# Placing the rounding copies and rests of weights anew over three engines, with another load order, in a gated cross-attention and LoRA-FFN kernel

## The chip, the cores and the metric

One Trainium2 chip, all eight of its cores. Each core takes two of the sixteen batch entries and runs the whole block for them; the weights are the same on every core and each core loads its own copy. The cores don't talk to each other. The metric is the device time in microseconds of the slowest core.

## The reference

For each batch entry (256 tokens of width 256, 256 context rows of width 256), with 16 heads of 64 columns and an FFN of 1024 columns:

```
n   = layernorm(x)
q   = n @ Wq ;  k, v = context @ Wkv                       # 256 -> 1024 each
p   = softmax(clip(where(mask, q k^T / 8, -max), -5, 5))   # per head
x   = x + tanh(g_xattn) * ((p v) @ Wo + bo)
n   = layernorm(x)
e   = argmax(n @ gate_W^T + gate_b)                        # one of 8 experts per token
h   = relu(n @ wi_W^T + wi_b + (n @ lora_A[e]^T) @ lora_B[e]^T)
x   = x + tanh(g_ffn) * (h @ wo_W^T + wo_b)
```

All inputs and outputs are fp32. The kernel reaches fp32-like accuracy with TensorE's fp32r format: each operand is split into a rounded part (hi) and what the rounding left (lo, the rest), and each product is three matmuls, hi x hi, hi x lo and lo x hi.

## The kernel before

The work is cut into steps, written as `what batch.index`. Batch entries are 0 and 1. For each of four groups of four heads there is a step q and a step k (two 128-row blocks of the transposed projection, 12 matmuls of 256 columns), and there are four steps v (half of the columns, one block of 128 context rows each). For each of eight head pairs there is a step scores (24 matmuls), a step clip, a step probs (two exponentials, one written rounded and one in fp32, and their difference as the rest), a step apply (12 matmuls with v; the same matmuls also sum the probabilities), den (copies the sums) and norm (five VectorE instructions that invert the sums and multiply). Steps o (two pairs each) round the attention output and take its rest; wo multiplies it with Wo; x2 adds the residual. Then x2_stats, x2_norm, x2T (turned by TensorE), gateT and gate, choose (about a dozen small VectorE instructions for the expert), downT, up with add_lora (four steps), and y (two steps).

A weight piece passes four engines: SyncE issues its load (`w:wq 0.1` is the second piece of Wq), one engine copies it into fp32r (`hi:wq 0.1`), one subtracts that from the loaded piece (`lo:wq 0.1`), and TensorE waits for both, the rest only ahead of the third of its three matmul groups. wq and wk come in four pieces of 256 KB (512 columns on 128 partitions), wv, wo, wi and wf in two of 512 KB (1024 columns), the gate in one of 40 KB (80 columns), LoRA in two of 256 KB. In the same way a step q, k, v or xT is evacuated from PSUM by ScalarE (hi) and then by VectorE (lo); the rest also frees the PSUM bank. There are two banks for all projections, taken in turn by TensorE's order (`wait_bank`, line 349), so each projection waits for the rest of the one two before it.

Every engine runs its steps strictly in the order of a list written out by hand, or by a planner, at the top of the file: TENSOR_ORDER, SCALAR_ORDER, VECTOR_ORDER, GPSIMD_ORDER and SYNC_ORDER (lines 15 to 60). A step first waits for the semaphores of what it needs, and everything behind it on the engine stands with it; on SyncE a wait stands before all later loads. `fill` in TENSOR_ORDER is two matmuls on an identity that keep TensorE at work until data are there (line 619); eleven more stand at the start.

Places that the prediction speaks of: the rounding of weights is line 513 (ScalarE's `evac`), GpSimd's rests of weights are line 464, VectorE's are line 793 (its `sub`), GpSimd's rest of the context is line 474, of o line 470 and of probs line 489, the residual's bias is line 496 and x2_bias line 506. x_norm and x2_norm are line 811, clip line 903. SyncE's waits that matter are these:

```python
                    if b == 0:

                        wait_split(sp, "lora")
                    else:

                        wait(sp, xT_mm, b)
                        wait(sp, res_biased, b, -1)
```

They stand ahead of the loads residual 0.0 and residual 1.0. The load of x 1.0 waits for TensorE's xT 0.0, those of wi for all rests of wq, those of wf for all rests of wk, because they share buffers. VectorE's step up waits for the rest of its half of wf for the same reason (its output lies where the loaded piece was).

Of the kernel before, what the change touches and what calls it, by code (L numbers as in the profile page):

```python
# [1038 lines left out]
```

## Time and profile before

| what | value |
|---|---|
| time, median of 3 runs | 134.35 us (133.76 to 135.5) |
| time of the profiled execution | 134.26 us |
| span of its slowest core (core 5), first to last instruction | 132.5 us |
| spans of all cores | 131.8 to 132.5 us |
| mean granted TensorE clock, over the cores | 0.997 to 1.000 |
| busy: TensorE, VectorE, ScalarE, GpSimd | 123.5, 96.1, 85.0, 78.6 us |
| bytes moved by DMA | 9.39 MB |

The profile is of one execution, on its slowest core. The time of an execution is longer than the span by 1.76 us, which lie before the first and after the last instruction. A row of a timeline gives the start and the length of an instruction; successive instructions of one engine overlap a little, so a step's cost is read from start to start. In brackets stands the idle time of the engine before the instruction and whose work ended it. The matmuls' ends are modelled; several matmuls of one kind in a row are merged into one row with their count.

### The profile page before, as it was taken

What the parts mean: (1) busy time and instruction counts of PE and PEld (TensorE: products, weight loads), DVE (VectorE), ACT (ScalarE), POOL (GpSimd) and SP (SyncE); (2) the same over time, 40 slices, a digit from 0 to 9 for tenths busy, and PEclk for the clock granted to TensorE, in tenths of its full rate; (3) what the DMA queues carried; (4) which work ended last, traced back from release to release, by engine and by line L of the source; (5) the groups of instructions that cost most, each with busy time, mean ns of one, the idle gap of its engine ahead of it and who ended that gap; (6) DMA issues with size and microseconds to landing.
All of it is one profiled execution on the core that took longest, in us unless ns stands there. A gap on an engine that the chain in (4) does not pass through costs nothing.

```text
span 132.5 us, 2659 instructions; the slowest of 8 cores (131.8 to 132.5 us)
## 1 busy us (share of the span) xinstructions
PE 123.5 (93%) x1002; PEld 114.0 (86%) x1002; DVE 96.1 (73%) x208; ACT 85.0 (64%) x135; POOL 78.6 (59%) x65
## 2 busy tenths in 40 slices
...
PEclk9999999999999999999999999999999999999999
...
DMA packets 4332, 9.39 MB, mean 71 GB/s; under 512 B 608, under 2 KB 1120, under 8 KB 4320
## 3 DMA queue, kind: packets, MB, share of 16 engines
...
## 4 chain that ended last, share of the span: by engine, by line
PE 49%; ACT 15%; DVE 15%; POOL 7%; issue 6%; DMA 5%; SPq 1%; ACTq 0%; DVEq 0%; POOLq 0%
PE g_ps L678 7%; PE g_ps L784 7%; PE o_ps L661 6%; POOL probs_lo_part L489 5%; PE g_ps L707 5%; PE g_ps L693 5%; PE s_ps L641 5%; DMA x_in<-in_x 5%; PE s_ps L764 4%; PE g_ps L722 4%; ACT probs_hi_part L528 4%; ACT exp_s L529 4%; PE s_ps L722 4%; DVE o_raw L827 2%; DVE den_T L823 2%
## 5 line engine op out<-in xcount | busy, mean ns | idle before, releaser
L489 POOL TENSOR_TENSOR probs_lo_part<-exp_s,probs_hi_part 128x1024 fp32r<-128x1024 f32 x16 | 38.5, 2407 | 13.3 <-ACT exp_s L529 13.2
L903 DVE SCALAR_TENSOR_TENSOR exp_s<-s_ps,bound 128x1024 f32<-128x1024 f32 x16 | 19.5, 1217 | 1.0 <-PE o_ps L661 0.7
L528 ACT ACTIVATE probs_hi_part<-exp_s 128x1024 fp32r<-128x1024 f32 x16 | 16.9, 1053 | 1.5 <-DVE exp_s L903 1.4
L529 ACT ACTIVATE exp_s<-exp_s 128x1024 f32<-128x1024 f32 x16 | 16.7, 1046 | 0.0
L661 PE MATMUL o_ps<-probs_lo_part,v_hi 128*128 128x256 f32 x64 | 10.6, 289 | 0.5 <-POOL probs_lo_part L489 0.4
L470 POOL TENSOR_TENSOR oT_lo<-o_raw,oT_hi 128x512 fp32r<-128x512 f32 x8 | 10.4, 1303 | 0.9 <-ACT oT_hi L513 0.9
L661 PE MATMUL o_ps<-probs_hi_part,v_hi 128*128 128x256 f32 x64 | 10.7, 289 | 0.0
L661 PE MATMUL o_ps<-probs_hi_part,v_lo 128*128 128x256 f32 x64 | 10.2, 282 | 0.0
L661 PEld LDWEIGHTS o_ps<-probs_lo_part,v_hi 128*128 128x128 f32 x64 | 8.7, 191 | 1.1 <-POOL probs_lo_part L489 1.0
L661 PEld LDWEIGHTS o_ps<-probs_hi_part,v_hi 128*128 128x128 f32 x64 | 8.7, 188 | 0.6
L661 PEld LDWEIGHTS o_ps<-probs_hi_part,v_lo 128*128 128x128 f32 x64 | 8.8, 190 | 0.0
L535 ACT ACTIVATE o_raw<-o_ps 64x256 f32<-64x256 f32 x16 | 6.1, 382 | 3.3 <-PE o_ps L661 3.0
L513 ACT ACTIVATE oT_hi<-o_raw 128x512 fp32r<-128x512 f32 x8 | 5.0, 628 | 5.0 <-DVE o_raw L831 5.0
L784 PE MATMUL g_ps<-wf_hi,inter_hi 128*128 128x256 f32 x32 | 8.0, 287 | 0.1
L513 ACT ACTIVATE xT_hi<-g_ps 128x512 fp32r<-128x512 f32 x3 | 1.8, 594 | 9.7 <-PE g_ps L608 9.7
L797 DVE BATCH_NORM_STATS2 stats<-x_in 128x6 f32<-128x256 f32 x6 | 2.4, 418 | 7.7 <-DMA x_in<-in_x 7.7
L784 PE MATMUL g_ps<-wf_lo,inter_hi 128*128 128x256 f32 x32 | 7.8, 283 | 0.0
L641 PE MATMUL s_ps<-qT_hi,kT_hi 64*128 64x256 f32 x64 | 7.8, 311 | 0.0
L823 DVE STREAM_TRANSPOSE den_T<-o_raw 128x256 f32<-128x256 f32 x16 | 7.0, 437 | 1.0 <-ACT o_raw L536 0.9
L457 POOL TENSOR_TENSOR rstd<-var_eps,neg_half 128x2 f32<-128x2 f32 x4 | 2.8, 697 | 8.1 <-DVE var_eps L806 8.1
L464 POOL TENSOR_TENSOR wq_lo<-w_buf,wq_hi 128x512 fp32r<-128x512 f32 x2 | 3.0, 1524 | 7.6 <-ACT wq_hi L513 7.6
L827 DVE STREAM_TRANSPOSE o_raw<-den_inv 128x256 f32<-128x256 f32 x16 | 7.1, 446 | 0.5
...
## 6 DMA issues: line engine op xcount, KB each, us to landing
w_buf<-in_Wk SPq DMA_DIRECT2D x4, 256.0 KB, 5.7
w_buf<-in_Wq SPq DMA_DIRECT2D x4, 256.0 KB, 7.5
...
x_in<-in_x SPq DMA_DIRECT2D x3, 256.0 KB, 5.1
c_in<-in_ctxT SPq DMA_DIRECT2D x2, 256.0 KB, 5.8
```

Source lines behind the costliest of these rows:

```text
L470: pool.tensor_tensor(oT[1][:, 2 * k:2 * k + 2, :], o_raw[:, s:s + 2, :], as_f32(oT[0][:, 2 * k:2 * k + 2, :]), ALU.subtract).then_inc(o_lo, 1)
L489: pool.tensor_tensor(lo, exp_s[:, k % 2, heads, :, :], as_f32(hi), ALU.subtract) \
L528: act.activation(probs[0][:, k % 2, :, :, :], c, ACT.Exp, scale=SCALE).then_inc(exp_hi, 1)
L529: act.activation(c, c, ACT.Exp, scale=SCALE).then_inc(exp_done, 1)
L641: last = pe.matmul(s_ps[a][:, h, j, :], kT[kp][rows, slot, a, keys], qT[qp][rows, slot, a, :], start=j == 0 and n == 0, stop=j == JC - 1 a ...
L661: last = pe.matmul(o_ps[k % 2][:, h, :], v[vp][:, j, k, h:h + 2, :].rearrange("k a d -> k (a d)"), probs[pp][:, k % 2, h, j, :], start=n = ...
L678: last = pe.matmul(ps[:, T * a:T * a + T], wq[wp][:, c, cols], xT[xp][:, c, :], start=n == a == c == 0, stop=n == 2 and a == 1 and c == KC ...
L722: last = pe.matmul(ps[:, 0:D], oT[op][:, c, 128 * k:128 * k + 128], wo[wp][:, c, :], start=n == c == wp == 0, stop=n == 1 and c == NP - 1)
L784: last = pe.matmul(ps[:, 0:D], inter[ip][:, f, 128 * k:128 * k + 128], wf[wp][:, f, :], start=n == f == wp == 0, stop=n == 1 and f == FC - 1)
L823: dve.transpose(den_T[:, :], o_raw[:, slot, :]).then_inc(den_turned, 1)
L827: dve.transpose(o_raw[:, slot, :].rearrange("p (a b) -> p a b", b=32), den_inv[:, :, None].to_broadcast([128, T // 32, 32])).then_inc(inv_ ...
L903: last = dve.scalar_tensor_tensor(exp_s[:, k % 2, :, :, :].rearrange("p h j t -> p (h j) t"), s_ps[k % 2][:, :, :, :].rearrange("p h j t - ...
```

## The change

The five orders are replaced. TensorE's order differs by one fill ahead of k 0.0, by q 1.1 (now before scores 0.6 and 0.7) and by v 1.1 (now behind scores 1.0 and 1.1). SyncE loads in another order. The rounding of the gate goes from ScalarE to VectorE, its rest from VectorE to GpSimd; the rests of wq 0.1 and wk 0.3 go from VectorE to GpSimd, that of wq 0.3 from GpSimd to VectorE. tanh, the copies into fp32r, and the rests stand at other places of their engines' orders. (In the diff a fill's index is only a label: each fill is two matmuls.)

```diff
 TENSOR_ORDER = (
-    "fill 0.86, fill 0.85, k 0.0, fill 0.81, xT 0.0, k 0.1, q 0.0, v 0.0, scores 0.0, v 0.1, q 0.1, scores 0.1, "
-    "v 0.2, q 0.2, apply 0.0, k 0.2, v 0.3, scores 0.2, scores 0.3, apply 0.1, k 0.3, q 0.3, scores 0.4, "
-    "scores 0.5, xT 1.0, apply 0.2, k 1.0, q 1.0, apply 0.3, v 1.0, scores 0.6, scores 0.7, q 1.1, apply 0.4, "
-    "apply 0.5, k 1.1, v 1.1, scores 1.0, scores 1.1, apply 0.6, q 1.2, apply 0.7, v 1.2, scores 1.2, "
-    "scores 1.3, k 1.2, k 1.3, apply 1.0, q 1.3, apply 1.1, wo 0.0, wo 0.1, apply 1.2, scores 1.4, scores 1.5, "
-    "apply 1.3, x2T 0.0, v 1.3, gateT 0.0, scores 1.6, gate 0.0, scores 1.7, apply 1.4, downT 0.0, up 0.0, "
-    "apply 1.5, add_lora 0.0, up 0.1, add_lora 0.1, apply 1.6, up 0.2, apply 1.7, add_lora 0.2, up 0.3, "
-    "add_lora 0.3, wo 1.0, wo 1.1, y 0.0, x2T 1.0, y 0.1, gateT 1.0, up 1.0, gate 1.0, up 1.1, up 1.2, "
-    "downT 1.0, up 1.3, add_lora 1.0, add_lora 1.1, add_lora 1.2, add_lora 1.3, y 1.0, y 1.1")
+    "fill 0.172, k 0.0, fill 0.173, xT 0.0, k 0.1, q 0.0, v 0.0, scores 0.0, v 0.1, q 0.1, scores 0.1, v 0.2, "
+    "q 0.2, apply 0.0, k 0.2, v 0.3, scores 0.2, scores 0.3, apply 0.1, k 0.3, q 0.3, scores 0.4, scores 0.5, "
+    "xT 1.0, apply 0.2, k 1.0, q 1.0, apply 0.3, v 1.0, q 1.1, scores 0.6, scores 0.7, apply 0.4, apply 0.5, "
+    "k 1.1, scores 1.0, scores 1.1, v 1.1, apply 0.6, q 1.2, apply 0.7, v 1.2, scores 1.2, scores 1.3, k 1.2, "
+    "k 1.3, apply 1.0, q 1.3, apply 1.1, wo 0.0, wo 0.1, apply 1.2, scores 1.4, scores 1.5, apply 1.3, x2T 0.0, "
+    "v 1.3, gateT 0.0, scores 1.6, gate 0.0, scores 1.7, apply 1.4, downT 0.0, up 0.0, apply 1.5, add_lora 0.0, "
+    "up 0.1, add_lora 0.1, apply 1.6, up 0.2, apply 1.7, add_lora 0.2, up 0.3, add_lora 0.3, wo 1.0, wo 1.1, "
+    "y 0.0, x2T 1.0, y 0.1, gateT 1.0, up 1.0, gate 1.0, up 1.1, up 1.2, downT 1.0, up 1.3, add_lora 1.0, "
+    "add_lora 1.1, add_lora 1.2, add_lora 1.3, y 1.0, y 1.1")
 
 SCALAR_ORDER = (
-    "hi:wk 0.0, ctx 0.0, hi:wq 0.0, k 0.0, hi:wk 0.1, xT 0.0, hi:wv 0.0, k 0.1, q 0.0, hi:wq 0.1, v 0.0, "
-    "hi:wq 0.2, hi:wv 0.1, v 0.1, probs 0.0, q 0.1, hi:gate 0.0, hi:wq 0.3, hi:wk 0.2, v 0.2, hi:wk 0.3, q 0.2, "
-    "probs 0.1, k 0.2, den 0.0, v 0.3, hi:wo 0.0, hi:wo 0.1, probs 0.2, k 0.3, den 0.1, q 0.3, ctx 1.0, "
-    "probs 0.3, xT 1.0, hi:lora 0.1, den 0.2, k 1.0, tanh 0.0, o 0.0, q 1.0, probs 0.4, den 0.3, v 1.0, "
-    "probs 0.5, hi:wf 0.0, q 1.1, o 0.1, den 0.4, hi:wi 0.0, probs 0.6, k 1.1, den 0.5, probs 0.7, v 1.1, "
-    "hi:lora 0.0, den 0.6, hi:wi 0.1, probs 1.0, q 1.2, v 1.2, den 0.7, probs 1.1, k 1.2, o 0.2, o 0.3, k 1.3, "
-    "den 1.0, q 1.3, probs 1.2, den 1.1, probs 1.3, hi:wf 0.1, o 1.0, den 1.2, probs 1.4, x2T 0.0, den 1.3, "
-    "v 1.3, gateT 0.0, o 1.1, probs 1.5, den 1.4, downT 0.0, probs 1.6, den 1.5, up 0.0, probs 1.7, up 0.1, "
-    "den 1.6, den 1.7, up 0.2, o 1.2, up 0.3, o 1.3, x2T 1.0, gateT 1.0, downT 1.0, up 1.0, up 1.1, up 1.2, "
-    "up 1.3")
+    "hi:wk 0.0, ctx 0.0, hi:wk 0.1, k 0.0, hi:wq 0.0, xT 0.0, hi:wv 0.0, k 0.1, tanh 0.0, hi:wq 0.1, q 0.0, "
+    "v 0.0, hi:wq 0.2, hi:wv 0.1, v 0.1, probs 0.0, q 0.1, hi:wo 0.0, hi:wk 0.2, v 0.2, q 0.2, hi:wk 0.3, "
+    "probs 0.1, hi:wq 0.3, k 0.2, hi:wo 0.1, v 0.3, den 0.0, probs 0.2, den 0.1, k 0.3, ctx 1.0, probs 0.3, "
+    "q 0.3, xT 1.0, k 1.0, den 0.2, q 1.0, o 0.0, probs 0.4, den 0.3, probs 0.5, hi:wf 0.0, v 1.0, q 1.1, "
+    "den 0.4, o 0.1, probs 0.6, k 1.1, den 0.5, probs 0.7, hi:lora 0.1, v 1.1, hi:lora 0.0, den 0.6, q 1.2, "
+    "probs 1.0, v 1.2, probs 1.1, hi:wi 0.0, k 1.2, den 0.7, k 1.3, o 0.2, o 0.3, q 1.3, den 1.0, probs 1.2, "
+    "den 1.1, probs 1.3, o 1.0, den 1.2, hi:wi 0.1, probs 1.4, x2T 0.0, v 1.3, den 1.3, gateT 0.0, o 1.1, "
+    "probs 1.5, den 1.4, downT 0.0, probs 1.6, den 1.5, up 0.0, probs 1.7, den 1.6, up 0.1, o 1.2, hi:wf 0.1, "
+    "den 1.7, up 0.2, o 1.3, up 0.3, x2T 1.0, gateT 1.0, downT 1.0, up 1.0, up 1.1, up 1.2, up 1.3")
 
 VECTOR_ORDER = (
     "x_stats 0.0, x_stats 0.1, x_norm 0.0, k 0.0, lo:wk 0.1, xT 0.0, lo:wq 0.0, k 0.1, lo:wv 0.0, q 0.0, "
-    "lo:wq 0.1, bounds 0.0, v 0.0, clip 0.0, v 0.1, x_stats 1.0, lo:wv 0.1, q 0.1, clip 0.1, v 0.2, lo:wk 0.3, "
-    "q 0.2, x_stats 1.1, lo:gate 0.0, k 0.2, v 0.3, clip 0.2, x_norm 1.0, lo:wo 0.0, clip 0.3, k 0.3, norm 0.0, "
-    "q 0.3, norm 0.1, xT 1.0, clip 0.4, k 1.0, q 1.0, biases 0.0, clip 0.5, norm 0.2, norm 0.3, v 1.0, clip 0.6, "
-    "q 1.1, clip 0.7, norm 0.4, k 1.1, norm 0.5, v 1.1, clip 1.0, lo:lora 0.1, lo:lora 0.0, clip 1.1, q 1.2, "
-    "v 1.2, norm 0.6, norm 0.7, k 1.2, clip 1.2, k 1.3, q 1.3, clip 1.3, norm 1.0, x2 0.0, norm 1.1, "
-    "x2_stats 0.0, x2 0.1, x2_stats 0.1, clip 1.4, x2_norm 0.0, norm 1.2, x2T 0.0, clip 1.5, v 1.3, norm 1.3, "
-    "choose 0.0, clip 1.6, norm 1.4, clip 1.7, up 0.0, norm 1.5, up 0.1, norm 1.6, norm 1.7, up 0.2, x2 1.0, "
-    "up 0.3, x2_stats 1.0, x2 1.1, x2_stats 1.1, x2_norm 1.0, y 0.0, x2T 1.0, y 0.1, choose 1.0, up 1.0, up 1.1, "
-    "up 1.2, up 1.3, y 1.0, y 1.1")
+    "bounds 0.0, v 0.0, clip 0.0, v 0.1, lo:wv 0.1, q 0.1, x_stats 1.0, clip 0.1, v 0.2, x_stats 1.1, q 0.2, "
+    "x_norm 1.0, hi:gate 0.0, lo:wo 0.0, clip 0.2, k 0.2, v 0.3, lo:wq 0.3, clip 0.3, k 0.3, norm 0.0, q 0.3, "
+    "xT 1.0, norm 0.1, clip 0.4, k 1.0, biases 0.0, q 1.0, clip 0.5, norm 0.2, norm 0.3, v 1.0, clip 0.6, q 1.1, "
+    "clip 0.7, norm 0.4, k 1.1, norm 0.5, clip 1.0, v 1.1, lo:lora 0.1, lo:lora 0.0, clip 1.1, q 1.2, v 1.2, "
+    "norm 0.6, k 1.2, norm 0.7, k 1.3, clip 1.2, q 1.3, clip 1.3, norm 1.0, norm 1.1, x2 0.0, x2 0.1, "
+    "x2_stats 0.0, x2_stats 0.1, clip 1.4, x2_norm 0.0, norm 1.2, x2T 0.0, clip 1.5, v 1.3, norm 1.3, "
+    "choose 0.0, clip 1.6, norm 1.4, clip 1.7, up 0.0, norm 1.5, norm 1.6, up 0.1, norm 1.7, x2 1.0, "
+    "x2_stats 1.0, up 0.2, x2 1.1, x2_stats 1.1, up 0.3, x2_norm 1.0, y 0.0, x2T 1.0, y 0.1, choose 1.0, up 1.0, "
+    "up 1.1, up 1.2, up 1.3, y 1.0, y 1.1")
 
 GPSIMD_ORDER = (
-    "lo:wk 0.0, ctx 0.0, x_rstd 0.0, lo:wq 0.2, ones 0.0, probs 0.0, lo:wk 0.2, lo:wq 0.3, x_rstd 1.0, "
-    "probs 0.1, probs 0.2, lo:wo 0.1, ctx 1.0, probs 0.3, o 0.0, probs 0.4, probs 0.5, lo:wf 0.0, o 0.1, "
-    "probs 0.6, probs 0.7, probs 1.0, lo:wi 0.0, o 0.2, probs 1.1, residual 0.0, o 0.3, probs 1.2, probs 1.3, "
-    "x2_rstd 0.0, o 1.0, x2_bias 0.0, lo:wi 0.1, probs 1.4, probs 1.5, probs 1.6, o 1.1, probs 1.7, lo:wf 0.1, "
-    "o 1.2, o 1.3, residual 1.0, x2_rstd 1.0, x2_bias 1.0")
+    "lo:wk 0.0, ctx 0.0, x_rstd 0.0, lo:wq 0.1, ones 0.0, lo:wq 0.2, probs 0.0, lo:wk 0.2, x_rstd 1.0, "
+    "probs 0.1, lo:wk 0.3, lo:gate 0.0, probs 0.2, ctx 1.0, lo:wo 0.1, probs 0.3, o 0.0, probs 0.4, probs 0.5, "
+    "lo:wf 0.0, o 0.1, probs 0.6, probs 0.7, probs 1.0, probs 1.1, residual 0.0, o 0.2, lo:wi 0.0, o 0.3, "
+    "probs 1.2, probs 1.3, x2_rstd 0.0, x2_bias 0.0, o 1.0, probs 1.4, lo:wi 0.1, probs 1.5, o 1.1, probs 1.6, "
+    "probs 1.7, o 1.2, residual 1.0, o 1.3, lo:wf 0.1, x2_rstd 1.0, x2_bias 1.0")
 
 SYNC_ORDER = (
-    "w:wk 0.0, ctx 0.0, x 0.0, w:wq 0.0, w:wk 0.1, w:wv 0.0, w:wq 0.1, w:wq 0.2, smalls 0.0, w:wv 0.1, x 1.0, "
-    "w:wk 0.2, w:wk 0.3, w:wq 0.3, w:gate 0.0, w:wo 0.0, w:wo 0.1, ctx 1.0, w:wi 0.0, w:wi 0.1, w:wf 0.0, "
-    "lora 0.0, lora 0.1, residual 0.0, w:wf 0.1, residual 1.0, store 0.0, store 0.1, store 1.0, store 1.1")
+    "w:wk 0.0, ctx 0.0, x 0.0, w:wk 0.1, w:wq 0.0, w:wv 0.0, smalls 0.0, w:wq 0.1, w:gate 0.0, w:wq 0.2, "
+    "w:wv 0.1, w:wk 0.2, w:wo 0.0, w:wk 0.3, x 1.0, w:wo 0.1, lora 0.0, w:wq 0.3, ctx 1.0, w:wi 0.0, lora 0.1, "
+    "w:wf 0.0, residual 0.0, w:wi 0.1, residual 1.0, w:wf 0.1, store 0.0, store 0.1, store 1.0, store 1.1")
```

The semaphores of the rests of q, k, v and o become one for each step of a batch entry, so that steps on different engines could signal them in any order; apply therefore waits for both v steps of its half. VectorE and GpSimd get a branch that rounds a weight piece, and VectorE one for o's rest, which no order uses.

```diff
+        def events(name, n):
+            sems = [ctx.enter_context(nc.semaphore(f"{name}{i}")) for i in range(n)]
+            return sems
...
-        q_lo = event("q_lo", NG)
-        k_lo = event("k_lo", NG)
+        q_lo = events("q_lo", NG)
+        k_lo = events("k_lo", NG)
...
-        v_lo = event("v_lo", 4)
+        v_lo = events("v_lo", 4)
...
-        o_lo = event("o_lo", NG)
+        o_lo = events("o_lo", NG)
...
         def wait(eng, sem, b, k=0):
+            if isinstance(sem, list):
+                at = b * len(sem) + k
+                if at >= 0:
+                    eng.wait_ge(sem[at % len(sem)], at // len(sem) + 1)
+                return
...
                         if vp == LO:
-                            wait(pe, v_lo, b, 1 + 2 * (k // (NP // 2)))
+                            for j in range(JC):
+                                wait(pe, v_lo, b, j + 2 * (k // (NP // 2)))
...
+                elif what.startswith("hi:"):
+                    name = what[3:]
+                    _, _, buf, w = PIECES[name][k]
+                    wait_piece(dve, name, k)
+                    dve.tensor_copy(w[0], buf).then_inc(rounded[name][k], 1)
```

## Rows read from the trace of the kernel before

**Rows 1.** The page: busy time and share by engine; granted TensorE clock, in tenths.

```profile
PE 123.5 (93%) x1002; PEld 114.0 (86%) x1002; DVE 96.1 (73%) x208; ACT 85.0 (64%) x135; POOL 78.6 (59%) x65
...
PEclk9999999999999999999999999999999999999999
```

**Rows 2.** TensorE's waits: step <- whom: us in total, times, longest.

```profile
PE g_ps L749 <- DVE down_s L793: 1.2, 1, 1.2
...
PE g_ps L678 <- DVE kT_lo L793: 0.7, 1, 0.7
...
PE g_ps L736 <- DVE x2T_lo L793: 0.6, 1, 0.6
...
PE g_ps L608 <- DVE c_in L811: 0.4, 1, 0.4
```

**Rows 3.** The chain of waits: start us, us, what.

```profile
1.64 6.00 DMA x_in<-in_x
...
10.56 0.66 PE g_ps L608 x4
...
31.60 1.40 PE g_ps L693 x12
```

**Rows 4.** TensorE's timeline: start us, us, line, out<-in, count [idle before].

```profile
37.94 0.63 PE L693 MATMUL g_ps<-cT_hi,wk_hi 128*128 128x256 f32 x4
...
39.80 0.74 PE L678 MATMUL g_ps<-xT_hi,wq_hi 128*128 128x256 f32 x4
...
66.46 0.64 PE L661 MATMUL o_ps<-probs_lo_part,v_hi 128*128 128x256 f32 x4
...
67.77 0.73 PE L678 MATMUL g_ps<-xT_hi,wq_hi 128*128 128x256 f32 x4 [0.68 <-DVE kT_lo L793]
```

**Rows 5.** The timelines of GpSimd (one row) and VectorE (two).

```profile
37.70 1.29 POOL L474 TENSOR_TENSOR cT_lo<-c_in,cT_hi 128x512 fp32r<-128x512 f32 x1
...
39.05 0.69 DVE L793 TENSOR_TENSOR xT_lo<-g_ps,xT_hi 128x512 fp32r<-128x512 f32 x1
...
67.03 0.69 DVE L793 TENSOR_TENSOR kT_lo<-g_ps,kT_hi 128x512 fp32r<-128x512 f32 x1
```

**Rows 6.** GpSimd's timeline (two rows) and VectorE's: rests of 512-column pieces.

```profile
23.68 1.29 POOL L464 TENSOR_TENSOR wk_lo<-w_buf,wk_hi 128x512 fp32r<-128x512 f32 x1
...
24.93 1.75 POOL L464 TENSOR_TENSOR wq_lo<-w_buf,wq_hi 128x512 fp32r<-128x512 f32 x1
...
11.02 0.68 DVE L793 TENSOR_TENSOR wk_lo<-w_buf,wk_hi 128x512 fp32r<-128x512 f32 x1
...
24.02 1.50 DVE L793 TENSOR_TENSOR wk_lo<-w_buf,wk_hi 128x512 fp32r<-128x512 f32 x1
```

**Rows 7.** GpSimd's timeline (one row) and VectorE's: the two layer norms.

```profile
79.36 1.30 POOL L470 TENSOR_TENSOR oT_lo<-o_raw,oT_hi 128x512 fp32r<-128x512 f32 x1
...
9.77 0.74 DVE L811 TENSOR_SCALAR x_in<-x_in,moments,rstd 128x256 f32<-128x256 f32 x2 [0.81 <-POOL rstd L457]
...
80.13 1.01 DVE L811 TENSOR_SCALAR x2n<-x,moments,rstd 128x256 f32<-128x256 f32 x2
```

**Rows 8.** GpSimd's timeline (one row) and VectorE's, 99 to 107 us.

```profile
99.29 2.41 POOL L464 TENSOR_TENSOR wf_lo<-w_buf,wf_hi 128x1024 fp32r<-128x1024 f32 x1
...
106.37 0.48 DVE L951 SCALAR_TENSOR_TENSOR x_in<-s_ps,tgate,x_in 128x256 f32<-128x256 f32 x1 [2.61 <-POOL x_in L496]
```

**Rows 9.** DMA issues from 4.0 to 4.2 us; SyncE's timeline.

```profile
w_buf<-in_Wq SPq DMA_DIRECT2D x1, 256.0 KB, 8.7
...
60.09 0.33 SPq L413 DMA_DIRECT2D x<-in_x  x1
```

**Rows 10.** ScalarE's timeline (two rows) and VectorE's, around 13 and 40 us.

```profile
12.88 0.60 ACT L513 ACTIVATE kT_hi<-g_ps 128x512 fp32r<-128x512 f32 x1
...
40.32 0.20 ACT L524 ACTIVATE tgate<-rows_in 128x2 f32<-128x2 f32 x1
...
14.12 1.21 DVE L793 TENSOR_TENSOR wv_lo<-w_buf,wv_hi 128x1024 fp32r<-128x1024 f32 x1
```

More of the change, by code:

```diff
@@ L470, in _ @@
                     pool.tensor_tensor(oT[1][:, 2 * k:2 * k + 2, :], o_raw[:, s:s + 2, :],
-                                       as_f32(oT[0][:, 2 * k:2 * k + 2, :]), ALU.subtract).then_inc(o_lo, 1)
+                                       as_f32(oT[0][:, 2 * k:2 * k + 2, :]), ALU.subtract).then_inc(o_lo[k], 1)
+                elif what.startswith("hi:"):
+                    name = what[3:]
+                    _, _, buf, w = PIECES[name][k]
+                    wait_piece(pool, name, k)
+                    pool.tensor_copy(w[0], buf).then_inc(rounded[name][k], 1)
                 elif what == "ctx":
@@ L884, in _ @@
                         sub(w[1], buf, w[0], split[name][k])
+                elif what.startswith("hi:"):
+                    name = what[3:]
+                    _, _, buf, w = PIECES[name][k]
+                    wait_piece(dve, name, k)
+                    dve.tensor_copy(w[0], buf).then_inc(rounded[name][k], 1)
+                elif what == "o":
+                    wait(dve, wo_mm, b, -1)
+                    wait(dve, o_hi, b, k)
+                    s = 2 * (k % 2)
+                    sub(oT[1][:, 2 * k:2 * k + 2, :], o_raw[:, s:s + 2, :], oT[0][:, 2 * k:2 * k + 2, :], o_lo[k])
                 elif what == "biases":
```

6 lines of the change are left out of this document (3 added, 3 removed).

## The prediction, made before the changed kernel was run

> **What bounds the kernel now.** I read the page's busy shares first: TensorE works 93% of the span and its granted clock is full in every slice [rows 1]. So the end can move only by idle time of TensorE, or by the start of its first needed work. The list of TensorE's own waits says how much there is: 1.2 us before the second routing transpose, 0.7, 0.6 and 0.4 us at three other steps [rows 2]. The chain of waits gives the start: x takes 6.0 us to land, and the turning of x (xT 0.0) begins at 10.56 us; behind it a k step, undisturbed, is twelve matmuls in 1.40 us [rows 3]. Then TensorE's timeline, for stretches slower than that, and the timelines of VectorE and GpSimd, for who came late there. Against 132.5 us of span the removable pauses are under 4 us: this case is about one to three per cent.
>
> **The sum is made against the profiled execution**, 134.26 us (span 132.5, and 1.76 around it); the median of the three runs is 134.35, 0.09 above, which I let stand.
>
> **Loads.** SyncE's first three loads (wk 0.0, context, x) keep their places, so x still lands at 7.64 and xT 0.0 still begins at 10.56 [rows 3]: the removal of a warming fill ahead of k 0.0 gains nothing, since TensorE then waits for x anyway. ScalarE now rounds wk 0.1 where it rounded wq 0.0; both pieces have 256 KB and the same place in the queue. The small rows move ahead of wq 0.1. The load that stood in wq 0.1's new place (the eighth) took 8.7 us to land [rows 9]; with an issue each half microsecond that is about 12.7, and ScalarE wants it behind k 0.1's copy, which ends at 13.48 [rows 10]. Were it late, q 0.0's copy would stand behind it, and scores 0.0 would wait. x 1.0 now has three weight loads more ahead of it; its first reader (x_stats 1.0) also stands later. wi 0.1 is now queued on SyncE behind residual 0.0, which waits for the LoRA rests and goes at about 60 us [rows 9], and wf 0.1 behind residual 1.0, which waits for GpSimd's residual 0.0. A load takes under 9 us [rows 9], so wi 0.1 is there by 70 and wf 0.1 by 80; hi:wi 0.1 now stands just before the probs of x2_norm's time, 80 us [rows 7], and wf 0.1's rest was done at 99.29 [rows 8]. Ten microseconds of cover each, cost nothing. Were it gone, ScalarE would stand in hi:wi 0.1 with probs 1.4 behind it.
>
> **Rests and copies.** VectorE gives up lo:wq 0.1 and lo:wk 0.3 and takes lo:wq 0.3: one 0.68 us piece less net. GpSimd gains one piece of 1.29 us net [rows 6], and lo:gate. The gate's rounding goes from ScalarE to VectorE; no row shows that copy there, nor lo:gate on GpSimd: 80 columns, so above nothing and below one 512-column piece (0.68 and 1.29). I take a quarter of that; both fall in the first 33 us, with TensorE's work ahead of them. ScalarE loses only this; its other copies trade places.
>
> **Semaphores.** q_lo, k_lo, v_lo and o_lo become one semaphore per step. On TensorE this is one wait more in each of sixteen apply steps. Below: nothing (a k step with its waits runs at 1.40). Above: one instruction slot each, 0.47 us for four matmuls and four weight loads, so 0.06 each and 0.9 in all. I take nothing, as the waits were met long before.
>
> **The stalls, one by one.**
> k 1.0 begins at 37.94 and q 1.0 at 39.80 [rows 4]: 1.86 instead of 1.40. Late there are the context's rest on GpSimd (to 38.99) and xT's rest on VectorE (to 39.74) [rows 5]. In the new orders ScalarE rounds the context ahead of probs 0.3 and no longer stands in hi:lora between; GpSimd does ctx 1.0 ahead of lo:wo 0.1 (1024 columns, 2.41 us for such a rest [rows 8]), VectorE xT 1.0 ahead of norm 0.1, of five instructions. By my walk along the new orders both come 2 us earlier. Gain 0.45; next late there would be o's normalisation for apply 0.3, with about 0.8 us to spare.
> q 1.3: from the last group of apply 1.0 (66.46) to 67.77 pass 1.31 us instead of some 0.48, a stop of 0.83 [rows 4], for k 1.2's rest, which VectorE did at 67.03 [rows 5] after norm 0.6 and norm 0.7. Now norm 0.7 comes after it: k 1.2's rest is done about 2 us earlier. Gain 0.83. norm 0.7 ends about when it did, so o 0.3 and its rest come no earlier, while wo 0.0 does: margin about 0.5 us by my walk along GpSimd's new order (residual 0.0, o 0.2, lo:wi 0.0, o 0.3).
> gateT 0.0: TensorE waits for x2T's rest [rows 2], on VectorE behind clip 1.4, x2_norm and norm 1.2. The first part was held up: x2_norm's two instructions took 1.01 us, x_norm's two took 0.74 [rows 7], and oT's rest was on GpSimd until 80.66. Now GpSimd does x2_bias first, which must wait for x2_norm. Gain 0.27; the rest of the wait stays.
> x2T 1.0: 0.4 us [rows 2]. Ahead of it VectorE stood 2.61 us for GpSimd's residual [rows 8], which now comes before o 1.3; lo:wf 0.1 (2.41 us) falls from before o 1.2 to after o 1.3. up 0.2 on VectorE waits for it, and x2 1.1 behind that. o 1.3's rest ends at a time T which wo 1.0 needs too; wf's rest ends at T+2.4, up 0.2 at T+3.1, wo 1.1 at about T+3.2. It just fits, and up 0.3 falls under GpSimd's rstd. Gain 0.4, bounds 0 and 0.4.
> A loss: lo:wi 0.1 now follows probs 1.4, and ends some 0.3 us into choose 0.0, whose instructions with two SBUF inputs it may hold (next part). TensorE's 1.2 us wait [rows 2] hangs on choose. Loss 0.2, bounds 0 and 0.5.
> Sum: 0.45 + 0.83 + 0.27 + 0.4 - 0.2 = 1.75; 134.26 - 1.75 = **132.5 us**.
>
> **The held-up pairs.** A VectorE piece of 512 columns (wk_lo) took 0.68 us while GpSimd was idle, but 1.50 when GpSimd was subtracting such a piece; GpSimd's next piece then took 1.75 instead of 1.29 [rows 6]. VectorE stood until GpSimd's first had ended and GpSimd then stood for VectorE.
> The Trainium skill (SBUF — State Buffer, section "SBUF: two separate sides") says that the port pair shared by the two is an exclusive lock, which the later of the two waits for, here for VectorE instructions with two SBUF inputs against GpSimd instructions that read SBUF. The two durations of wk_lo agree with it.
> It speaks against one placement. lo:wq 0.1 on GpSimd now meets lo:wv 0.0 on VectorE, which starts at 14.12 [rows 10] and which v 0.0 waits for. ScalarE's copy of k 0.1 ends at 13.48; then come tanh (0.20) and the rounding of 512 columns (0.60, like the copy), which overlap their neighbours by about a tenth each: GpSimd starts between 14.1 and 14.3. So VectorE is probably first, by a tenth or less, and then GpSimd waits, with lo:wq 0.1 not needed before q 0.1, three steps later. If GpSimd is first, VectorE loses up to the 1.29 us of GpSimd's piece; I take 1.2, and TensorE as much. By that rule, and with GpSimd first, the sum is 134.26 - 0.55 = 133.7.
>
> **Rivals.**
> 1. *GpSimd takes the port first* (chance 0.17): 1.2 us at v 0.0, on the slowest core, and the time is 133.7. For it: a margin of a tenth of a microsecond on eight cores. Against: both start times hang on the same copy of k 0.1, so the order should be the same everywhere.
> 2. *The stalls re-form* (0.17). TensorE's order is nearly the old one, so a step 2 us early meets the next late producer: o 0.3's rest at wo 0.0, a probs rest at apply 0.6 (margin 0.3 by my walk). Half of the 1.95 comes back and the loss stays: 133.5, up to 134.2.
> 3. *More goes than counted* (0.10): also the rest of gateT's wait and part of choose's 1.2 us, if VectorE comes out ahead everywhere: another 0.9, 131.6 or less.
> 4. *The clock falls in the longer gap* (0.05), the other side. With a fill less, TensorE's pause before xT 0.0 grows by a fill's four matmuls. If the grant falls from 2.4 to 1.2 GHz there, each microsecond of TensorE time at the lower level costs half a microsecond: from 3.5 us of it on the 1.75 is gone, with 9 us the time is 137.0. Against: the clock line is 9 in all slices [rows 1], the one with the present pause too.
> That the change doesn't do what it says is no rival: orders are executed as written.
>
> **How the numbers follow.** Forecast 0.51, 132.5, own range 131.5 to 133.3. A difference under 2% (2.7 us, below 131.65 or above 137.0) can hardly be told from none; my case lies inside it. Faster by over 2%: rival 3 with a quarter of the forecast's lower part, 0.23. Slower by over 2%: the far end of rival 4, and unseen late loads, 0.05. The rest 0.72. The range takes in rivals 1 and 2 and half of 3: 131.2 to 134.3.
>
> **What would show it.** k 1.0 in 1.4 us; no wait for kT_lo at q 1.3; x2_norm 0.0 at 0.74; lo:wv 0.0 at 1.21 and lo:wq 0.1 stretched (else rival 1); VectorE not waiting for residual 1.0; the 1.2 us before the routing transpose still there. I would be wrong if TensorE waits anew for a weight piece in the first 35 us, or if a probs rest comes late in the second half.

## The result, and the profile after the change

The changed kernel took 133.94 us (median of 20 runs, 132.96 to 135.71), beside 135.24 us for the kernel before in the runs beside it; the ratio is 0.9923, 95% interval 0.9894 to 0.9952. The forecast was 132.5 on 134.35, a ratio of 0.986. The sign held, and about half of the gain came: 133.94 us lies inside the wide range that takes in the rivals (131.2 to 134.3) and above the forecast's own (131.5 to 133.3). The profiled execution took 134.47 us, its span 132.4.

The page of the changed kernel (as in [rows 1]):

```profile
span 132.4 us, 2667 instructions; the slowest of 8 cores (130.3 to 132.4 us)
...
PE 122.7 (93%) x998; PEld 113.8 (86%) x998; DVE 96.1 (73%) x207; ACT 85.0 (64%) x134; POOL 81.5 (62%) x67
...
PEclk9997799999999999999999999999999999999999
```

Two slices of the clock line are no longer at 9. The view of the cores, of the same execution:

```profile
core: us from the first to the last instruction, mean granted TensorE clock
core 0: 130.5 us, clock 0.999
core 1: 132.4 us, clock 0.987
...
core 3: 131.8 us, clock 0.984
...
core 7: 131.3 us, clock 1.000
```

The page shows the slowest core, and that is one of two whose granted clock fell. So two questions are to be kept apart: what the orders give on a core that is not hit, and what the clock takes where it falls. In all that follows a *fallen* core is one with a mean clock below 0.992, and spans are given for the others. Runs in which a whole die was slowed are left out throughout, and ratios and spans also leave out runs over 1.5% above the kernel's fastest, so that 0.9923 is not the quotient of the two medians.

First the core that was not hit. TensorE's waits on core 0 of the changed kernel (as in [rows 2]):

```profile
PE g_ps L764 <- DVE down_s L808: 1.3, 1, 1.3
...
PE g_ps L751 <- DVE x2T_lo L808: 0.5, 1, 0.5
PE g_ps L779 <- DVE inter_lo L992: 0.4, 1, 0.4
PE g_ps L622 <- DVE c_in L826: 0.4, 1, 0.4
PE g_ps L693 <- DVE qT_lo L808: 0.3, 1, 0.3
PE o_ps L676 <- issue: 0.2, 1, 0.2
```

The 0.7 us for kT_lo at q 1.3 is gone, and k 1.0 now runs from 37.97 to 39.37, in 1.40 us. Three waits are new: inter_lo (up 0.3), qT_lo (q 0.2) and o_ps (apply 0.2). Measured from group to group on TensorE they stop it for 0.54, 0.47 and 0.43 us.

What made q 0.2 late is on VectorE. Its timeline on core 0, and below it that of GpSimd:

```profile
13.27 1.22 DVE L808 TENSOR_TENSOR wv_lo<-w_buf,wv_hi 128x1024 fp32r<-128x1024 f32 x1
14.40 0.68 DVE L808 TENSOR_TENSOR qT_lo<-g_ps,qT_hi 128x512 fp32r<-128x512 f32 x1
15.00 2.57 DVE L920 TENSOR_SCALAR bound<-rows_in 128x4 f32<-128x4 uint8 x2
15.94 1.63 DVE L808 TENSOR_TENSOR v_lo<-g_ps,v_hi 128x512 fp32r<-128x512 f32 x1
17.60 1.22 DVE L929 SCALAR_TENSOR_TENSOR exp_s<-s_ps,bound 128x1024 f32<-128x1024 f32 x1
```

```profile
13.32 2.31 POOL L473 TENSOR_TENSOR wq_lo<-w_buf,wq_hi 128x512 fp32r<-128x512 f32 x1 [5.16 <-ACT wq_hi L527]
15.57 0.10 POOL L494 MEMSET down_s<- 128x4 f32 x1
...
15.69 0.95 POOL L496 MEMSET v_hi<- 128x1024 f32 x1
16.58 0.95 POOL L497 MEMSET v_lo<- 128x1024 f32 x1
17.49 1.28 POOL L473 TENSOR_TENSOR wq_lo<-w_buf,wq_hi 128x512 fp32r<-128x512 f32 x1
```

lo:wv 0.0 keeps its 1.22 us and GpSimd's lo:wq 0.1 is stretched to 2.31: VectorE was first, on all eight cores, as forecast. But the next VectorE step is bounds 0.0, two instructions of four columns that took 0.23 us in the kernel before, with the fills still 2 us away. Core 0 of the kernel before, VectorE and GpSimd:

```profile
16.49 0.23 DVE L894 TENSOR_SCALAR bound<-rows_in 128x4 f32<-128x4 uint8 x2
```

```profile
18.75 0.96 POOL L482 MEMSET v_hi<- 128x1024 f32 x1
```

Now the two last 2.57 us and end with the fills of ones 0.0, which write constants into buffers, at 17.57. v 0.0's rest and clip 0.0 end or start only then. The change had moved ones 0.0 from behind lo:wq 0.2 to ahead of it.

Now the core that was hit. TensorE on core 1, then its granted clock by stretches (us, busy time and count, granted clock, DMA share, GB/s):

```profile
10.57 0.66 PE L622 MATMUL g_ps<-ident,x_in 128*128 128x128 f32 x4 [2.12 <-DVE x_in L826]
11.17 1.01 PE L708 MATMUL g_ps<-cT_hi,wk_hi 128*128 128x256 f32 x4
...
13.69 1.05 PE L693 MATMUL g_ps<-xT_hi,wq_hi 128*128 128x256 f32 x4
```

```profile
11.00:12.00 1.00, 1.00 (x8) 0.72 0.92 274
12.00:13.00 1.00, 1.00 (x6) 0.50 1.18 329
13.00:14.00 1.00, 1.00 (x7) 0.50 0.90 293
...
15.00:16.00 1.00, 1.00 (x9) 1.00 1.00 340
```

After a pause of 2.12 us TensorE stands at the lower of its two levels, 1.2 GHz, for some 3.4 us; four matmuls take 0.85 instead of 0.47, and about 1.5 us are lost. Core 3 had 2.05 us of pause and the same fall; core 7 had 1.94 and none. In the trace of before the pauses at this place were 1.49 us at most.

### The profile page after: what moved, and what is told of

Its sections match the earlier page's. It is cut to its first block, busy times and chain, and to the rows that moved or that the text cites. A ratio compares the mean times of both kernels' runs of the same rounds, so it can differ in the third digit from the quotient of the medians.

```text
span 132.4 us, 2667 instructions; the slowest of 8 cores (130.3 to 132.4 us)
## 1 busy us (share of the span) xinstructions
PE 122.7 (93%) x998; PEld 113.8 (86%) x998; DVE 96.1 (73%) x207; ACT 85.0 (64%) x134; POOL 81.5 (62%) x67
## 4 chain that ended last, share of the span: by engine, by line
PE 53%; DVE 17%; POOL 11%; issue 6%; ACT 6%; DMA 5%; SPq 1%; DVEq 0%; POOLq 0%
PE o_ps L676 10%; PE g_ps L693 7%; PE g_ps L799 7%; PE g_ps L708 6%; POOL probs_lo_part L503 5%; PE s_ps L655 5%; DMA x_in<-in_x 5%; PE s_ps L737 4%; PE s_ps L779 4%; PE g_ps L722 4%; DVE exp_s L929 3%; POOL oT_lo L479 2%; POOL wi_lo L473 2%; DVE bound L920 2%; ACT probs_hi_part L542 2%
## 5 line engine op out<-in xcount | busy, mean ns | idle before, releaser
L503 POOL TENSOR_TENSOR probs_lo_part<-exp_s,probs_hi_part 128x1024 fp32r<-128x1024 f32 x16 | 39.2, 2452 | 10.9 <-ACT exp_s L543 10.9
L808 DVE TENSOR_TENSOR kT_lo<-g_ps,kT_hi 128x512 fp32r<-128x512 f32 x8 | 5.5, 688 | 2.2 <-ACT kT_hi L527 2.2
L527 ACT ACTIVATE kT_hi<-g_ps 128x512 fp32r<-128x512 f32 x8 | 4.7, 591 | 3.7 <-PE g_ps L708 3.6
```

The lines of the kernel that those rows point to most:

```text
L503: pool.tensor_tensor(lo, exp_s[:, k % 2, heads, :, :], as_f32(hi), ALU.subtract) \
L527: act.activation(out_, in_, func).then_inc(done, 1)
```

## The experiments

Theory A: the clock took the missing half. Theory B, later C: the missing half lies in new stops of TensorE, each to be priced by itself. The table has, for each kernel, the ratio to before (runs of before on the same chip, median 134.1 to 134.3 us; 135.24 in the first row, 135.07 for h1), the median span of the cores that are not fallen (131.7 to 131.8 in before, where its cores are listed), and the runs with a fallen core.

| run | ratio, 95% interval | median span | runs with a fallen core |
|---|---|---|---|
| the changed kernel, first time | 0.9923 [0.9894, 0.9952] | 130.8 | 13 of 20 |
| g1, the changed kernel again | 0.9931 [0.9900, 0.9962] | 130.5 | 3 of 12 |
| e1, a fill back | 0.9935 [0.9899, 0.9971] | 130.6 | 5 of 11 |
| e5, fills between | 0.9928 [0.9896, 0.9960] | 130.7 | 0 of 12 |
| e3, three places back | 0.9995 [0.9963, 1.0027] | 131.6 | 4 of 12 |
| f1, fills and ones 0.0 | 0.9864 [0.9822, 0.9906] | 130.2 | 0 of 6 |
| g2, ones 0.0 alone | 0.9872 [0.9842, 0.9901] | 130.0 | 0 of 5 |
| h1, bounds 0.0 early | 0.9876 [0.9843, 0.9908] | 129.95 | see below |
| f2, up 0.0 first | 1.0182 [1.0137, 1.0226] | 131.9 | 6 of 6 |
| e2, before without fills | 0.9999 [0.9965, 1.0033] | 131.5 | 4 of 12 |
| f3, before with more fills | 0.9999 [0.9968, 1.0030] | 132.1 | 0 of 12 |
| g3, before, k 1.2 first | 1.0019 [0.9992, 1.0047] | 132.1 | 1 of 10 |

**The clock: e1, e2, e5, f3.**

```diff
 e1, changed kernel, TENSOR_ORDER
-fill 0.172, k 0.0, fill 0.173, xT 0.0,
+fill 0.174, fill 0.172, k 0.0, fill 0.173, xT 0.0,
 e5, changed kernel, TENSOR_ORDER
-k 0.0, fill 0.173, xT 0.0,
+k 0.0, fill 0.173, fill 0.174, fill 0.175, fill 0.176, xT 0.0,
 e2, kernel before, TENSOR_ORDER
-fill 0.86, fill 0.85, k 0.0,
+k 0.0,
 f3, kernel before, TENSOR_ORDER
-k 0.0, fill 0.81, xT 0.0,
+k 0.0, fill 0.81, fill 0.174, fill 0.175, fill 0.176, xT 0.0,
```

> The changed kernel with one warming fill put back ahead of k 0.0, so that two stand there as before the change; nothing else differs. Theory A (the removed fill lets k 0.0 end about 0.45 us earlier while x comes no earlier, so TensorE's pause before xT 0.0 grows, to 2.05 and 2.12 us on the two cores where the granted clock then fell to 0.50, and on those cores some 1.5 us of the gain are given back): the longest pause before xT 0.0 falls to about 1.7 us, every core's granted clock is 0.995 or more, the slowest core's span falls from 132.4 to 131.3 us or less, and the time goes from 0.992 of the kernel before to 0.980 to 0.987 of it. Theory B (the missing part of the gain lies in new stops later on, before q 0.2, apply 0.2 and up 0.3, and at x2T 1.0, and the clock is of no account): those four stops and the ratio of 0.992 stay as they are, within 0.3%.

> The kernel before, without its two fills ahead of k 0.0; nothing else differs. In its own trace the pauses before xT 0.0 are 0.33 to 1.49 us and no core's granted clock falls; two fills are 0.9 us. Theory A: pauses grow to at most 2.3 us; where one passes some 2 us the granted clock falls to 0.50 for about 3.5 us behind it, on one to four of the eight cores, and that core's span grows by 1.3 to 1.7 us; the time is 1.005 to 1.012 of the kernel before. Theory B, and the step of the prediction that the removal costs nothing because TensorE then waits for x anyway: every core's clock stays at 0.995 or more and the ratio is 1.000 within 0.3%.

> The changed kernel with three more fills put between k 0.0 and xT 0.0, where TensorE waits for x (1.3 to 1.4 us of matmuls by the length of one fill, 0.45 us); k 0.0 stays early. Theory A: the pause before xT 0.0 falls below 1 us on all cores, no granted clock below 0.995, slowest span 131.3 us or less, ratio to the kernel before 0.980 to 0.987; on cores where x comes early (pause of 0.7 us or less) xT 0.0 is late by up to 1.3 us, but these are not the slowest ones, whose spans were 130.3 to 130.9. Theory B: the ratio stays at 0.992, or rises by up to 0.5% where the fills hold up xT 0.0.

> The kernel before with three more fills between k 0.0 and xT 0.0, nothing else: the same cure as e5, on the other kernel. In the runs of before on this chip a core with a granted clock of 0.985 to 0.987 stood in 8 of 33 and made 135.1 us of 134.0. Theory A' (the fall comes from the pause before xT 0.0 in both kernels, only more often after the change): no core below 0.99 in any run, median 133.9 to 134.1 us, ratio 0.995 to 1.000. Rival (the fall of before has another cause): a core below 0.99 in about a quarter of the runs as before, ratio 1.000 to 1.004.

The cause holds, the price does not. With fills in the pause no core fell in 30 runs (e5, f1, f3), while of the 71 runs of before beside all these kernels but h1, on three chips, 19 had a fallen core. In e2 core 1 paused longer still, and fell:

```profile
10.85 0.66 PE L608 MATMUL g_ps<-ident,x_in 128*128 128x128 f32 x4 [2.47 <-DVE x_in L811]
```

```profile
12.00:14.00 2.00, 2.00 (x11) 0.50 0.87 274
```

But e2's ratio is 0.9999, e1's falls did not go, and e5, free of falls, still has 0.9928. The kernel before falls too, in one run in four; a fall costs a run some 1.0 to 1.2 us in both kernels (134.2 against 133.0 in g1, 135.0 to 135.3 against 134.0 to 134.1 in the kernel before) and nearly cancels in the ratio where it is as frequent in both. On one chip it stood in 3 of 12 runs after (g1) and 4 of 20 before. That the change makes it more frequent is not shown; the first time it stood in 13 of 20 runs, but the clocks of the runs of before there are not known, and 14 of those 20 took 134.9 to 136.3 us, as runs with a fall do elsewhere. Theory A explains the profiled 134.47 us and not the ratio.

**Three places put back: e3.**

```diff
 GPSIMD_ORDER
-lo:wq 0.1, ones 0.0, lo:wq 0.2,
+lo:wq 0.1, lo:wq 0.2, ones 0.0,
 SCALAR_ORDER
-probs 0.2, den 0.1, k 0.3,
+probs 0.2, k 0.3, den 0.1,
 VECTOR_ORDER
-norm 1.5, norm 1.6, up 0.1,
+norm 1.5, up 0.1, norm 1.6,
```

> The changed kernel with three places put back as they stood before the change: the ones 0.0 fills behind lo:wq 0.2 on GpSimd, k 0.3 ahead of den 0.1 on ScalarE, up 0.1 ahead of norm 1.6 on VectorE. The clock's cause is left as it is. What TensorE's excess pauses in the changed kernel give: 0.47 us before q 0.2, 0.43 before apply 0.2, 0.56 before up 0.3. Theory B: bounds 0.0 on VectorE takes 0.9 us or less in place of 2.4 to 2.6 (the two fills of 0.95 us each no longer hold it), and the three pauses fall below 0.2 us each; the core that suffered no fall of the clock has a span 1.0 to 1.3 us shorter (about 129.5 to 130.0 us), the ratio goes to 0.981 to 0.986. Theory A: the pauses may go, but time returns at the next wait (up 0.3's to wo 1.0's, q 0.2's to the scores), under 0.4 us stays, the ratio is 0.989 to 0.992 and cores whose clock falls (0.984 to 0.987) are still there in most runs.

Theory B's numbers missed: the ratio went up to 0.9995. Its three pauses are gone, but TensorE's waits on core 1 show what stands in their place:

```profile
PE s_ps L737 <- ACT oT_hi L527: 0.7, 1, 0.7
PE g_ps L693 <- DVE qT_lo L808: 0.5, 1, 0.5
...
PE o_ps L676 <- issue: 0.3, 1, 0.3
PE g_ps L708 <- DVE qT_lo L808: 0.2, 1, 0.2
```

With k 0.3 ahead of den 0.1, VectorE waits 1.18 us for ScalarE at q 0.3, and stops of 0.32, 0.67 and 0.48 us open at k 1.0, q 1.1 and apply 0.5 for 0.43 saved. With up 0.1 ahead of norm 1.6, wo 1.0 stops 0.80 us for 0.56 saved. By these pauses the two placements of the change were worth having; neither was run alone. In the first 36 us nothing came in place of q 0.2's pause; so ones 0.0 was tried alone.

**ones 0.0 alone, and bounds 0.0 moved instead: f1, g1, g2, h1.** g1 is the changed kernel as it is. f1 is g2's edit with e5's.

```diff
 g2, GPSIMD_ORDER
-lo:wq 0.1, ones 0.0, lo:wq 0.2,
+lo:wq 0.1, lo:wq 0.2, ones 0.0,
 h1, VECTOR_ORDER
-lo:wq 0.0, k 0.1, lo:wv 0.0, q 0.0, bounds 0.0, v 0.0,
+lo:wq 0.0, bounds 0.0, k 0.1, lo:wv 0.0, q 0.0, v 0.0,
```

> The changed kernel with three fills between k 0.0 and xT 0.0 (as in e5) and with ones 0.0 back behind lo:wq 0.2 on GpSimd; of the three edits of e3 this is the one whose pause went and did not come back in its trace. Theory C (each edit counts by its own pause, and of the three of e3 the two others were worth having: k 0.3 ahead of den 0.1 opened 0.32 + 0.67 + 0.46 us of new pauses for 0.43 removed, up 0.1 ahead of norm 1.6 opened 0.80 for 0.56): the pause of 0.48 us before q 0.2 goes and none of over 0.15 us comes in its place before 60 us; cores' median span 130.2 to 130.4 against 130.7 with the fills alone; no fall of the clock; ratio 0.987 to 0.990. Theory B' (the time returns at the next wait, as with e3 as a whole): median span 130.6 or more, ratio 0.992 to 0.995.

> The changed kernel itself, on the same chip and against the same runs of before as the two beside it: how often does a core's granted clock fall in it, and what does an undisturbed core gain? Theory A' (the change makes the fall of the clock before xT 0.0 more frequent): a core at 0.984 to 0.987 in about half of the runs against a quarter to a third in the kernel before, the fallen core 1.1 to 1.5 us longer than the others. Theory C (the gain on undisturbed cores is itself too small: 0.43 at k 1.0, 0.83 at q 1.3, 0.10 at gateT 0.0 and 0.3 in the last 45 us, less 0.47 before q 0.2 and 0.43 before apply 0.2, which is 0.8): median span of undisturbed cores 130.8 us against 131.75 in before. Both may hold; ratio 0.990 to 0.995.

> The changed kernel with ones 0.0 behind lo:wq 0.2 on GpSimd and nothing else, without the three fills of f1. Theory C: bounds 0.0 on VectorE takes under 1 us in place of 2.4 to 2.6, the pause before q 0.2 is gone, undisturbed cores have a median span of 130.2 to 130.4 us, 0.45 to 0.55 less than the changed kernel beside it; falls of the clock are as frequent as in that kernel, so that the ratio is 0.987 to 0.991, and 132.6 us stands only in runs without a fall.

> The changed kernel with bounds 0.0 moved on VectorE from behind q 0.0's rest to a place behind lo:wq 0.0, some 3 us earlier, into a gap of 0.6 us in which VectorE waits for ScalarE's k 0.1 and GpSimd stands idle; ones 0.0 stays where the change put it. It asks whether the cost is that VectorE's small step stands still while GpSimd works (first lo:wq 0.1, then the two fills of 0.95 us), or something else that ones 0.0 ahead of lo:wq 0.2 does. Standing still: bounds 0.0 takes 0.2 to 0.3 us as in the kernel before, the pause before q 0.2 goes as in g2, undisturbed cores' median span is 129.9 to 130.2 us, ratio 0.985 to 0.990. Something else (v's buffers filled too early, or lo:wq 0.2 late): the pause of 0.47 us stays, span 130.5, ratio 0.991 to 0.994. Where the smalls come too late for it, bounds 0.0 waits for them and holds up k 0.1 and lo:wv 0.0 by as much.

Against g1 on the same chip, g2 took 0.5 us off the span (130.5 to 130.0), and the ratio went from 0.9931 to 0.9872. VectorE in g2, core 0, and GpSimd:

```profile
15.00 0.73 DVE L920 TENSOR_SCALAR bound<-rows_in 128x4 f32<-128x4 uint8 x2
15.94 0.69 DVE L808 TENSOR_TENSOR v_lo<-g_ps,v_hi 128x512 fp32r<-128x512 f32 x1 [0.21 <-ACT v_hi L527]
16.55 1.22 DVE L929 SCALAR_TENSOR_TENSOR exp_s<-s_ps,bound 128x1024 f32<-128x1024 f32 x1
...
19.05 1.22 DVE L808 TENSOR_TENSOR wv_lo<-w_buf,wv_hi 128x1024 fp32r<-128x1024 f32 x1
```

```profile
13.38 2.25 POOL L473 TENSOR_TENSOR wq_lo<-w_buf,wq_hi 128x512 fp32r<-128x512 f32 x1 [4.49 <-ACT wq_hi L527]
16.50 1.30 POOL L473 TENSOR_TENSOR wq_lo<-w_buf,wq_hi 128x512 fp32r<-128x512 f32 x1 [0.88 <-ACT wq_hi L527]
...
18.75 0.97 POOL L497 MEMSET v_lo<- 128x1024 f32 x1
```

bounds 0.0 waits only for what is left of lo:wq 0.1, and clip 0.0 starts at 16.55 instead of 17.60. h1 leaves the fills where the change put them and takes VectorE's step out of their way:

```profile
12.02 0.23 DVE L920 TENSOR_SCALAR bound<-rows_in 128x4 f32<-128x4 uint8 x2
```

0.23 us, as before the change, and the same gain as g2's. So it is this pair that costs, not the place of the fills in itself. The starts of TensorE's groups say the same: the least time on any core from xT 0.0 to apply 0.0 is 13.36 us in the kernel before, 13.92 in the changed kernel and in g1, 13.35 in g2 and 13.36 in h1. (On h1's chip most cores have a mean clock of 0.97 to 0.99, in both kernels. In h1's trace that is a stretch of 7 to 15 us, beginning between 20 and 24 us, in which 0.81 was granted; its spans are those of the cores at 0.992 and above, ten in all, and its count of falls says nothing.) f1 adds the fills and has the steadiest times, 132.46 to 133.24 us in six runs, but its ratio cannot be told from g2's; its span is 0.5 us below that of e5, which has the same fills (130.7 to 130.2). All three lie below the changed kernel's ratio, though f1's interval overlaps it and g2's touches it, and the medians on one chip are 132.48 us (g2), 133.04 (the changed kernel) and 134.12 (before).

**A pause that both kernels have: f2.** f1 with up 0.0 in the pause before the second routing transpose.

```diff
 TENSOR_ORDER
-apply 1.4, downT 0.0, up 0.0, apply 1.5,
+apply 1.4, up 0.0, downT 0.0, apply 1.5,
```

> f1 with up 0.0 moved ahead of downT 0.0 on TensorE, so that its ten to twelve matmuls (about 1.4 us) lie in the pause of 1.48 us in which TensorE waits for the expert choice on VectorE. This asks what a pause of before and after alike is worth, which the change made 0.18 us longer. If the pause is on the path: it falls to 0.1 to 0.3 us, span 129.0 to 129.3, ratio 0.977 to 0.981. If what follows then waits on VectorE's norm and GpSimd's rests of the probabilities instead (they run 2.4 us each on GpSimd and it is continuously busy there): new pauses of 0.5 to 1.3 us at apply 1.5 to apply 1.7 or wo 1.0, ratio 0.984 to 0.990.

Slower by 1.8%, where both expectations had a gain. TensorE on core 5, and its clock:

```profile
90.80 0.74 PE L676 MATMUL o_ps<-probs_lo_part,v_hi 128*128 128x256 f32 x4 [1.30 <-POOL probs_lo_part L503]
91.38 0.40 PE L787 MATMUL g_ps<-downT,lora_w 128*128 128x256 f32 x2
93.75 1.22 PE L779 MATMUL g_ps<-x2T_hi,wi_hi 128*128 128x256 f32 x4 [1.97 <-DVE inter_lo L992]
```

```profile
91.00:93.00 2.00, 0.78 (x6) 0.95 0.01 4
93.00:95.00 2.00, 1.25 (x6) 0.50 0.00 0
...
99.00:101.00 2.00, 2.00 (x17) 0.84 0.00 0
```

The pause of 1.48 us is gone. The next probs rest on GpSimd is late by 1.30, and then up 0.1 waits 1.97 for the rest of up 0.0: PSUM banks are dealt out in TensorE's order, so up 0.1 now gets up 0.0's bank. In that second pause or just behind it the clock falls on seven cores of the eight. Core 2, with the same pauses, kept 1.00 and a span of 131.9, which is still 1.7 us more than f1's: that is the price of the stops, and about 2.2 us more (134.1 on the fallen cores) that of the clock.

**Two terms of the sum, each alone on the kernel before: g3, f4.**

```diff
 g3, VECTOR_ORDER
-norm 0.6, norm 0.7, k 1.2, clip 1.2,
+norm 0.6, k 1.2, norm 0.7, clip 1.2,
 f4, GPSIMD_ORDER
-probs 1.7, lo:wf 0.1, o 1.2, o 1.3, residual 1.0,
+probs 1.7, o 1.2, residual 1.0, o 1.3, lo:wf 0.1,
```

> The kernel before with one part of the change alone, the prediction's largest term: on VectorE, k 1.2's rest ahead of norm 0.7 instead of behind it. If the term is right the stop of 0.83 us before the third pass of q 1.3 goes to 0.1 or less and undisturbed cores' median span falls by 0.7 to 0.85 us to 131.0, ratio 0.993 to 0.996. If the time is given back (o 0.3 is then 0.6 us later, and wo 0.0 and 0.1 wait for its rest): a pause of 0.4 to 0.6 us at wo 0.0 or wo 0.1, median span 131.5 or more, ratio 0.998 to 1.000.

> The kernel before with the change's order of the last GpSimd work alone: residual 1.0 and lo:wf 0.1 behind o 1.2, lo:wf 0.1 last but for the second layer norm. The prediction's term: x2 1.0 on VectorE no longer waits 2.61 us for residual 1.0, and x2T 1.0's pause of 0.59 us on TensorE falls by 0.4. Theory C: x2 1.1, not x2 1.0, ends the chain to x2T 1.0, and it waited 0.88 us for the matmuls of wo 1.1 already; x2T 1.0's pause stays at 0.5 to 0.6 us, and VectorE waits some 0.5 to 1 us for lo:wf 0.1 at up 0.2 or up 0.3 instead. The time stays within what one look can tell of 134.1 us.

g3: the stop of 0.83 us [rows 4] is gone and nothing is won. apply 1.1 stops 0.44 us for a probs rest, and xT's turn of layer two, x2T 0.0, which had 0.17 us, stops 0.89:

```profile
81.39 0.63 PE L608 MATMUL g_ps<-ident,x2n 128*128 128x128 f32 x4 [0.73 <-DVE x2n L811]
```

```profile
79.80 1.45 DVE L811 TENSOR_SCALAR x2n<-x,moments,rstd 128x256 f32<-128x256 f32 x2
```

x2_norm 0.0 stands beside o 1.0's rest on GpSimd and takes 1.45 us, where it took 1.01 in the kernel before [rows 7]. My expectation had named wo 0.0 as the place where it returns; that missed.

f4, one run, 135.82 us, span 134.0. VectorE in f4:

```profile
106.90 0.69 DVE L966 SCALAR_TENSOR_TENSOR inter_lo<-g_ps,inter_hi 128x512 fp32r<-128x512 f32 x1 [5.28 <-POOL wf_lo L464]
107.51 0.48 DVE L951 SCALAR_TENSOR_TENSOR x_in<-s_ps,tgate,x_in 128x256 f32<-128x256 f32 x1
```

The wait for the residual became one for lo:wf 0.1, and x2T 1.0's pause grew from 0.59 to 1.47 us. The direction was theory C's; that it would be worse by so much was in neither.

## Why the prediction was half right

**The sum on one chip.** In the runs of g1 the span of an undisturbed core fell from 131.7 to 130.5 us. With bounds 0.0 free (g2) it fell to 130.0, by 1.7 us: the forecast's 1.75. So the largest part of what was missing is one mechanism, 0.5 us. Another 0.2 us lies outside the span: the time around it has a median of 1.76 to 1.88 us in the kernel before and its variants, and of 1.96 to 2.01 in the changed kernel and its variants.

That 1.7 meets 1.75 is partly luck. Core 5 before and core 7 after both begin xT 0.0 at 10.56 us, and can be laid side by side. apply 0.0 begins at 23.96 and 24.50, k 1.0 at 37.94 and 38.82, x2T 0.0 at 81.28 and 80.37; the spans are 132.5 and 131.3. So 0.54 us was lost up to apply 0.0 (the share of bounds 0.0) and 0.34 up to k 1.0 (apply 0.2), where the sum had nothing. Between k 1.0 and x2T 0.0 1.79 us was won, where the sum had 0.45 + 0.83 = 1.28, and in the rest 0.25, where it had 0.47. With bounds 0.0 free, what came unforecast between k 1.0 and x2T 0.0 about makes up for apply 0.2 and for the terms that did not come.

**The step that failed** is "Rests and copies" with "The held-up pairs": the first counts only pieces that change engine and takes new places in an order at nothing, and the only early pair that the second weighs is lo:wv 0.0 with lo:wq 0.1. ones 0.0 was a moved GpSimd step as well, with two fills of 0.96 us in the trace of before, and bounds 0.0 became its neighbour in time. Priced by these rows, it would have been up to two fills, 1.9 us, held on VectorE; 0.5 us of it reached the end. The Trainium skill (SBUF — State Buffer, section "Who interferes with whom") says that copy, cast and tensor_scalar instructions can enter VectorE's two-port modes, where their operands meet certain conditions, and then contend with GpSimd, while an instruction with two SBUF inputs contends only with a GpSimd instruction that reads SBUF. The trace agrees: bounds 0.0 (a TENSOR_SCALAR with one SBUF input) stood 2.0 us beside the fills, though in which mode it ran no row shows, and lo:wv 0.1 (two inputs) kept its 1.22 us beside them in g2. I had applied the rule's second half, and not looked for VectorE instructions of the first kind.

**The terms.**
- k 1.0: 1.40 us, gain 0.45. Right.
- q 1.3: the stop of 0.83 is gone. Right in place, wrong as a term: alone it gives back all (g3). By the traces it counts here because x2_norm 0.0, its next late step, came free in the same change (0.73 us, and no stop at x2T 0.0).
- gateT 0.0: x2_norm 0.0 took 0.73 us, as forecast; TensorE's pause fell only from 0.73 to 0.64, 0.09 instead of 0.27. TensorE came earlier too, which may be why.
- x2T 1.0: 0.4 forecast, 0.05 came (0.59 to 0.54). The wrong step is that VectorE's stand for the residual [rows 8] ended the chain. x2 1.1 ends it, and that waits for the matmuls of wo 1.1. VectorE in the changed kernel, core 0:

```profile
105.77 0.69 DVE L992 SCALAR_TENSOR_TENSOR inter_lo<-g_ps,inter_hi 128x512 fp32r<-128x512 f32 x1 [0.92 <-POOL wf_lo L473]
106.77 0.48 DVE L977 SCALAR_TENSOR_TENSOR x_in<-s_ps,tgate,x_in 128x256 f32<-128x256 f32 x1 [0.31 <-PE s_ps L737]
```

  It no longer stands for the residual, it stands for lo:wf 0.1, and then for TensorE.
- choose 0.0: loss 0.2 forecast; the pause went from 1.32 to 1.49. Right.
- Not in the sum: wo 1.0's stop of 0.51 and half of one of 0.5 at apply 1.7 went, and up 0.3's 0.54 came, one trade, as e3 showed. apply 0.2's 0.43 came; e3 removed it only at a higher price.
- Semaphores at nothing: no stop on TensorE speaks against it. The 0.2 us around the span goes with the kernels that have twelve semaphores more; that they are its cause was not tested apart.

**The rivals.** Rival 1 did not happen. Rival 2, stalls that re-form, took place in part, at up 0.3 and apply 0.2, neither of them a place that I had named; the stop at q 0.2 is no stall re-formed but a pair newly held up. Its 133.5 us lies near what came (0.9923 of 134.35 is 133.3), and that is luck. Rival 4 was thought out rightly, with 3.4 us at the lower level and 1.5 us lost, but given 0.05, on the ground that the clock line of before was full in every slice [rows 1]. That line is one execution; 19 of 71 runs of that same kernel had a fallen core.
